# Mixture stage of a two-block metaformer on one Trainium2 core: one expert at a time, or two

## The edit

Two experts are taken together. In the first mixture PE now issues the up products of experts k+2 and k+3 (sixteen matmuls, four chunks) and then the down products of experts k and k+1, for k = 0, 2, 4, ... . To make room, `hidden_psum` has three slots; four chunks use them in the order 0, 1, 2, 0 (`HSLOT`), so that the fourth chunk of a batch waits for the gelu of the first chunk of the same batch (`HPREV`). `hidden` in SBUF has eight buffers instead of four. The two banks of `w_psum` are gone: the transposes write side by side into bank 0 of `y_psum`, wait for expert 0's `weighted` first, and ACT copies both in one instruction; PE waits for that copy before the next down products into this bank. The transposes of a unit stand at k = 2 now. At the start of the stage the first transposes go ahead of the first up products, and two experts' up products are issued before the loop over k.

The core of the diff:

```diff
-            hs = sbuf(ctx, "hidden", [P, 2 * CH0, 2, TW])
+            hs = sbuf(ctx, "hidden", [P, 4 * CH0, 2, TW])
-            hp = psum(ctx, "hidden_psum", [P, 2, 2, 512])
+            hp = psum(ctx, "hidden_psum", [P, 3, 2, 512])
-            wps = psum(ctx, "w_psum", [P, 2, 512])
+            BATCH = 2 * CH0
+            HSLOT, HPREV = (0, 1, 2, 0), (1, 4, 4, 3)
...
                     def transpose(u):
                         pe.wait_ge(top2_done, TOP2_STEPS * (u + 1))
-                        wait(pe, copied, 2 * u)
+                        wait(pe, weighted, 2 * E * (u - 1) + 1)
                         for b in range(2):
-                            pe.transpose(wps[:, b, 0:GW], wst[:, b].rearrange("p s r -> p (s r)"), ident[0:GW, 0:GW])\
-                                .then_inc(transposed, 1)
+                            pe.transpose(yp[:, 0, GW * b:GW * b + GW], wst[:, b].rearrange("p s r -> p (s r)"),
+                                         ident[0:GW, 0:GW]).then_inc(transposed, 1)
...
-                        wait(pe, gelu_done, SN * (2 * u + b) + s - 1)
+                        wait(pe, gelu_done, SN * (2 * u + b) + s + 1 - HPREV[s % BATCH])
                         for a in range(2):
-                            o = hp[:, s % 2, a, 0:TW]
+                            o = hp[:, HSLOT[s % BATCH], a, 0:TW]
...
-                        for k in range(2 * E):
-                            if k == 1 and move:
+                        for k in range(0, 2 * E, 2):
+                            if k == 2 and move:
                                 transpose(u + 1)
-                            if k + 1 < 2 * E:
-                                ups(u, (k + 1) // E, (k + 1) % E)
-                            elif not last:
-                                ups(u + 1, 0, 0)
-                            downs(u, k // E, k % E)
+                            for j in (k + 2, k + 3):
+                                if j < 2 * E:
+                                    ups(u, j // E, j % E)
+                                elif not last:
+                                    ups(u + 1, 0, j - 2 * E)
+                            if k == 2 and move:
+                                pe.wait_ge(copied, u + 2)
+                            for j in (k, k + 1):
+                                downs(u, j // E, j % E)
 
+                    transpose(0)
                     ups(0, 0, 0)
-                    transpose(0)
+                    ups(0, 0, 1)
+                    pe.wait_ge(copied, 1)
...
                     def copy_weights(u):
+                        act.wait_ge(transposed, 2 * u + 2)
                         for b in range(2):
-                            act.wait_ge(transposed, 2 * u + b + 1)
                             wait(act, wt_stored[b], 16 * SUB * u)
-                            act.activation(wtt[:, b], wps[:, b, 0:GW], ACT.Copy).then_inc(copied, 1)
+                        act.activation(wtt[:].rearrange("p b w -> p (b w)"), yp[:, 0, 0:2 * GW], ACT.Copy).then_inc(copied, 1)
...
-                            wait(act, down_done, 2 * SN * u + k + 1 - 2 * CH0)
-                            act.activation(hs[:, k % (2 * CH0)], hp[:, k % 2, :, 0:TW], ACT.Gelu, bias=b1[:, e, c:c + 1])\
+                            wait(act, down_done, 2 * SN * u + k + 1 - 2 * BATCH)
+                            act.activation(hs[:, k % (2 * BATCH)], hp[:, HSLOT[k % BATCH], :, 0:TW], ACT.Gelu, bias=b1[:, e, c:c + 1])\
-                            if k == 2 * CH0 + 1 and move:
+                            if k == 2 * BATCH - 1 and move:
                                 copy_weights(u + 1)
-                            if k == CH0 * (SLOT[GAP_STEP] + 3) - 1 and top2:
+                            if k == CH0 * (SLOT[GAP_STEP] + 5) - 1 and top2:
                                 tanh(u + 2)
```

More of the change, by code:

```diff
@@ L684, in store_weights @@
                         for b in range(2):
-                            sp.wait_ge(copied, 2 * u + b + 1)
+                            sp.wait_ge(copied, u + 1)
                             for s in range(SUB):
@@ L748, in downs @@
                             for a in range(2):
-                                mm = pe.matmul(yp[C * a:C * a + C, e % 2, 0:TW], w2[:, e, c, :], hs[:, s % (2 * CH0), a, :],
+                                mm = pe.matmul(yp[C * a:C * a + C, e % 2, 0:TW], w2[:, e, c, :], hs[:, s % (2 * BATCH), a, :],
                                                start=(c == 0), stop=(c == CH0 - 1))
```

## The computation

```
logits = xf @ Wg + bg                       # 8 experts
w = softmax of the two largest logits, 0 for the other six experts
out = sum over e of w[e] * (gelu(xf @ W1[e] + b1[e]) @ W2[e] + b2[e])    # W1[e]: 64x256, W2[e]: 256x64
x = x + out
```

## Where the time went without the edit

| | |
|---|---|
| Median of 3 runs | 2855.93 us (2854.09 to 2857.69) |
| Profiled execution, its own time | 2858.54 us |
| Its span, first to last instruction | 2856.4 us |
| PE busy | 2607.2 us, 91% of the span |
| ACT, DVE busy | 1577.0 us (55%), 1506.7 us (53%) |
| Mean granted TensorE clock | 0.963 |

### Its profile

One profiled execution on the slowest core, in us unless ns is written; L12 is line 12 of the kernel. 1 busy time (PEld: TensorE's weight loads), 2 busy tenths in 40 slices (PEclk: granted clock), 3 DMA queues, 4 the chain that ended last, 5 costly groups with the idle time before them and its releaser, 6 DMA issues. The chain is left out here.

```text
span 2856.4 us, 40307 instructions
## 1 busy us (share of the span) xinstructions
PE 2607.2 (91%) x11180; PEld 1431.2 (50%) x11180; DVE 1506.7 (53%) x2823; ACT 1577.0 (55%) x2263; POOL 509.9 (18%) x408
## 2 busy tenths in 40 slices
PE   7966786999999999999999999999799999288897
PEld 2312444555555555555555555555377777133343
DVE  7925885444444444444444444443379998254545
ACT  6712664555555555555555555555456665266665
POOL 4413772000000000000000000000068887000000
PEclk9988998999999999999999999999899999599998
DMA  5476775334342434333343424343122323465552
GB/s 166 148 170 151 201 200 155 85 79 93 70 97 65 98 69 93 79 84 87 76 95 68 97 65 98 73 89 81 25 78 107 114 109 116 125 172 157 149 161 76
DMA packets 159531, 308.44 MB, mean 108 GB/s; under 512 B 38082, under 2 KB 151650, under 8 KB 152162
## 3 DMA queue, kind: packets, MB, share of 16 engines
q1 hardware_dynamic: 157442, 304.39, 41.4%
q10 hardware_dynamic: 2016, 3.21, 0.3%
HBM read 210.12 MB, written 97.39 MB: 108 GB/s over the span
## 5 line engine op out<-in xcount | busy, mean ns | idle before, releaser
L786 ACT ACTIVATE hidden<-hidden_psum,b 128x896 f32<-128x896 f32 x896 | 853.9, 1004 | 705.7 <-PE hidden_psum L735 705.7
L852 DVE SCALAR_TENSOR_TENSOR weighted<-y_psum,b,w_bc 128x448 f32<-128x448 f32 x448 | 306.4, 684 | 922.9 <-PE y_psum L749 909.7
L749 PE MATMUL y_psum<-hidden,w 128*64 128x448 f32 x3584 | 773.3, 552 | 1.4 <-DVE weighted L852 1.4
L734 PE MATMUL hidden_psum<-tokens,w1hi 128*128 128x448 f32 x1792 | 705.9, 394 | 13.9 <-DMA ident<-in_ident 11.1
L735 PE MATMUL hidden_psum<-tokens,w1lo 128*128 128x448 f32 x1792 | 660.4, 369 | 0.0
L734 PEld LDWEIGHTS hidden_psum<-tokens,w1hi 128*128 128x128 f32 x1792 | 336.8, 188 | 332.8 <-ACT hidden L786 294.2
L749 PEld LDWEIGHTS y_psum<-hidden,w 128*64 128x64 f32 x3584 | 217.8, 136 | 349.7 <-issue 244.0
L735 PEld LDWEIGHTS hidden_psum<-tokens,w1lo 128*128 128x128 f32 x1792 | 338.0, 189 | 24.3
L198 ACT ACTIVATE ln_r<-ln_var,eps 128x448 f32<-128x448 f32 x280 | 177.4, 634 | 226.3 <-PE ln_var L183 135.9
L158 PE MATMUL ln_xc<-X,centre 128*128 (+1 forms) x448 | 224.6, 585 | 79.0 <-DVE X L613 56.6
L1048 POOL MEMSET pad_lo<- 128x116 f32 (+1 forms) x4 | 0.8, 265 | 1590.9 <-POOLq L670 1590.9
(11 more groups left out here) (124 smaller groups left out, 2255.2 us busy)
## 6 DMA issues: line engine op xcount, KB each, us to landing
w_bc<-scr_wtok SPq DMA_DIRECT2D x112, 896.0 KB, 10.5
tokens<-scr_split SPq DMA_DIRECT2D x224, 224.0 KB, 3.6
scr_split<-hi SPq DMA_DIRECT2D x112, 224.0 KB, 2.0
scr_split<-lo SPq DMA_DIRECT2D x112, 224.0 KB, 2.0
scr_xn<-xn SPq DMA_DIRECT2D x56, 224.0 KB, 2.0
tokens_plus_y<-scr_xn SPq DMA_DIRECT2D x56, 224.0 KB, 2.7
out<-out_tile SPq DMA_DIRECT2D x56, 224.0 KB, 2.0
X<-in_x SPq DMA_DIRECT2D x6, 1792.0 KB, 7.7
```

What stands on the lines that cost most here:

```text
L734: pe.matmul(o, w1hi[:, s * P:(s + 1) * P], S[:, b, a, :], start=True, stop=False)
L749: mm = pe.matmul(yp[C * a:C * a + C, e % 2, 0:TW], w2[:, e, c, :], hs[:, s % (2 * CH0), a, :], start=(c == 0), stop=(c == CH0 - 1))
L786: act.activation(hs[:, k % (2 * CH0)], hp[:, k % 2, :, 0:TW], ACT.Gelu, bias=b1[:, e, c:c + 1])\
L852: dve.scalar_tensor_tensor(out=pr[:, e % 2], in0=yp[:, e % 2, 0:TW], scalar=b2[:, e:e + 1], in1=WB[:, b, e, :], op0=ALU.add, op1=ALU.mult) ...
```

## Forecast, written ahead of the run

PE was taken to bound the kernel, losing time at each change between up and down products; 2858.5 - 76.8 - 1.0 = 2780.7 us, less 2.6 for the median, gave 2778 us, own range 2773 to 2785.

## On the chip

Change in run time: -2.7%.

The changed kernel takes 2777.61 us in the median (2776.1 to 2780.38, 4 runs), the kernel before 2855.44 (2854.09 to 2857.69, 4 runs). The ratio is 0.9728, 95% interval 0.9711 to 0.9745: faster by 78 us. The profiled execution took 2777.68 us, with a span of 2775.5 us; before it was 2856.4 us.

The account below looks back on a forecast made before the run.

Parts of the forecast that it names:

- Edit 1: PE's loop: batches of 6.64 us against 6.986 for two periods, 0.346 us saved in each of 222, 76.8 us.
- the kind of product: PE pays at each change between up and down products, some 0.10 us over the 0.205 us step beside the ups.
- The rule that a weight load overlaps matmuls in flight only on other rows of the array: Skill rule on PE's ups: eight added ups would take about 3.0 us, not 1.64, so batching brings nothing; set aside.
- clock going to and fro: Skill warning: short PE idle times when cycling PSUM slots can swing the clock, adding to the slower case; not expected.
- Edit 2: Fourth chunk's wait for its batch's first gelu: slack 0.12 to 0.18 us, so no cost.
- a little wait: Rival: fourth chunk waits a little each batch; 2800 us at 0.1 us, 2822 at 0.2; chance 0.12.
- the slower case: Rival: PE stops behind each batch's third chunk for over 0.346 us; 2911 us at 0.6 us; chance 0.03.
- Edits 3 and 4: Loop's other waits (gelus, hidden buffers, weighing) and transposes in y_psum: cost 0, the transposes with 0.7 us of slack.
- Edit 5: Stage start, first transposes moved to the front: -3.5 to +2 us, taken as -1.
- Sum: Whole kernel: 2858.5 - 76.8 - 1.0 = 2780.7 us profiled; median 2.6 us lower, 2778.1, stated as 2778.

Follow-up runs that it names:

- Experiment 1: Changed kernel with PE's order put back to one expert at a time, slots, buffers, transposes and start kept: 2858.18 us, ratio 1.0001 to the kernel before.
- experiment 3: Kernel before with fp32 down matmuls of 128 columns instead of 64, result wrong, for timing only: 3373.52 us, ratio 1.181.
- 4: Changed kernel with fp32 down matmuls of 128 columns instead of 64, result wrong, for timing only: 3375.31 us, ratio 1.1815.
- experiment 7: Kernel before with fp32r down matmuls padded to 128 columns, w2 split in two parts, still eight instructions, some precision lost: 2757.4 us, ratio 0.9652.
- experiment 2: Changed kernel with two hidden_psum slots (order 0, 1, 0, 1) instead of three, order by two experts kept: 2918.22 us, ratio 1.0216.
- four copies: Changed kernel with four one-column ACT copies ahead of the first gelu of each batch: 2802.71 us (one run).
- experiment 6: Changed kernel with the stage's first transposes put back behind the first expert's up products: 2779.67 us (one run).

## Looking back

### Why the prediction was right, point by point

- **Edit 1, two experts at a time:** right in mechanism and size. 6.64 us was forecast for a batch, 6.640 is the mean over the loop ((1959.22 - 487.65 - 26 x 0.16) / 221). The second expert's downs cost what the end of the stage had shown in the earlier trace rows: 1.50 to 1.51 us. Experiment 1 shows that this is the whole gain in the loop, 3, 4 and 7 what the price belongs to: the text had "the kind of product", and it is its width.
- **The rule that a weight load overlaps matmuls in flight only on other rows of the array** ("TensorE: Matmul & The Clock Gate", The mechanism, in the Trainium skill) fails here for sixteen ups as for eight: steps of 0.205 us with loads on all 128 rows. The same section also lets a load run ahead into a background weight buffer, which the prediction left out; with that the steps don't conflict. The same page's clock going to and fro when PSUM slots are cycled is not seen in the loop: 1.00.
- **Edit 2, the fourth chunk:** no cost, right. The slack, 0.12 to 0.18 us by the text, is 0.18. Mis-sized was what lies behind it: I let a batch pay every shortfall in full, and up to 0.19 for an exposed load on top. But a load 0.08 us late costs nothing and one 0.19 us late costs 0.093. So "a little wait" at 0.1 us a batch was further off than I gave it, and experiment 2, where the third chunk's load is 0.65 us late, shows the slower case.
- **Edits 3 and 4, other waits and the transposes:** no cost, right. The batch with transposes takes 6.82 us and the one behind it 6.62, together 0.16 more than two, what a pair was counted at before. In the loop ACT and DVE wait for PE, not PE for them.
- **Edit 5, the start:** -1.5 us, counted from PE's first instruction, where I took -1, inside -3.5 to +2. PE resumed at 487.65, between my 484.4 and 490, since the clock was low for part of the chain only.
- **Sum:** 2777.6 for a forecast of 2778. That it fits to 0.4 us is partly luck: the runs scatter by 2 us or more to either side, and the stages around this one moved by 2.2 us between the two profiled executions.

### What to carry to other kernels

A PE that is shown busy at full clock can still lose time where consecutive products differ in array width, which shows in the differences of start times at each change, against the step inside a run. Batch products of one width to pay less often, and give the stage in between enough slots that the longer run does not wait for its own results (one slot too few turned 2.7% faster into 2.2% slower). Better, make the widths equal, if the full-width instruction is not much dearer in its format: experiments 3 and 7 both have eight full-width down instructions, at 0.376 us each in fp32 (18% slower) and 0.204 in fp32r (3.5% faster).

### What the runs showed of the hardware

- The trace holds two PE instructions for each fp32 product and one for each fp32r product. With 448 columns moving at full clock, two fp32 instructions of 64 columns on the two halves of the array run side by side: a pair takes 0.376 us ((3.23 - 1.72) / 4 in the earlier trace rows), as long as one fp32 instruction of 128 columns (experiment 3). An fp32r instruction of 128 columns takes 0.205 us, even when half of its weights are zeros (experiment 7).
- An up whose weight load starts with it, or just ahead of it, instead of a step ahead has a longer step behind it: 0.31 us behind each change to ups, 0.31 and 0.29 in experiment 2, 0.29 with four copies. In (7), where loads run ahead again, it is gone. This is 0.105 of the 0.346 us; 0.095 lie ahead of the first down (0.30 for 0.205) and 0.146 between the first down and the next up (1.65 for 1.50). What PE does in those stays open.
- The granted clock at the start: PE ran at clock 1.00 from about 473.4 us, stopped for 1.79 and, four ups later, for 1.54 us for gelus, and went on at 0.50 (1.2 GHz, steps of 0.37 us). In experiment 6 it did the same after stops of 1.41 and 1.70 us, for seven steps. The windows of the changed kernel, columns as above:

```profile
473.40:476.60 3.20, 1.41 (x7) 0.97 (x6) 1.23 (x5) 3.17 (x4) 0.00 (x0) 1.00 0.53 148
478.70:483.30 4.60, 4.60 (x12) 4.09 (x13) 0.00 (x0) 2.02 (x2) 0.00 (x0) 0.50 1.05 218
```

The twelve slow steps cost some 12 x 0.165 = 2.0 us, about as much as moving the transposes gained.
